# Attention scores from each head's own 32 rows, with one maximum for two heads

**Profile.** One profiled execution on the slowest core, in us unless ns is written; L12 is line 12 of the kernel. 1 busy time (PEld: TensorE's weight loads), 2 busy tenths in 40 slices (PEclk: granted clock), 3 DMA queues, 4 the chain that ended last, 5 costly groups with the idle time before them and its releaser, 6 DMA issues.

```text
span 399.9 us, 8048 instructions
## 1 busy us (share of the span) xinstructions
PE 344.5 (86%) x2423; PEld 259.0 (65%) x2424; DVE 267.1 (67%) x702; ACT 161.6 (40%) x333; POOL 51.3 (13%) x67
## 2 busy tenths in 40 slices
PE   3379999999999999969158999999999999999910
PEld 2277777777777777647035666777767777677610
DVE  4858889898988988846826555555555665555516
ACT  2337777777777777665002112211112212211210
POOL 5000000000000000000030111112212211112200
PEclk9779999999999999997559999999999999999965
DMA  6535544444444441017000101000010010000137
GB/s 213 192 121 175 157 140 136 147 139 142 138 141 138 139 143 28 16 34 298 0 26 5 37 27 29 26 28 26 28 39 26 26 39 26 26 26 26 26 88 258
DMA packets 19483, 34.73 MB, mean 87 GB/s; under 512 B 3616, under 2 KB 13856, under 8 KB 19456
## 3 DMA queue, kind: packets, MB, share of 16 engines
q1 hardware_dynamic: 17584, 29.28, 23.3%
q0 software_dynamic: 1872, 5.11, 4.3%
HBM read 25.59 MB, written 4.59 MB: 75 GB/s over the span
## 4 chain that ended last, share of the span: by engine, by line
PE 77%; DMA 8%; DVE 6%; issue 4%; SPq 2%; ACT 2%; POOL 0%; DVEq 0%; POOLq 0%; ACTq 0%
PE bank L1062 12%; PE ps_qk L1079 11%; PE ps_st L1062 9%; PE bank L882 8%; PE ps_x L898 8%; PE ps_st L891 8%; DMA work_a<-xn_dram,gidx 4%; PE ps_qk L934 4%; PE ps_qk L935 3%; PE ps_st L1071 3%; PE ps_x L1002 2%; PE ps_x L952 2%; PE ps_x L1040 2%; PE ps_x L1052 1%; DMA kz<-ks 1%
## 5 line engine op out<-in xcount | busy, mean ns | idle before, releaser
L614 DVE TENSOR_REDUCE mraw<-bank 128x2 f32<-128x512 f32 x128 | 84.5, 677 | 6.9 <-PE bank L882 6.1
L882 PE MATMUL bank<-kz,qs 128*128 128x256 f32 x256 | 59.1, 326 | 8.8 <-DMA kz<-ks 6.1
L484 ACT ACTIVATE work_a<-ps_st 128x1024 f32<-128x1024 f32 x64 | 62.9, 1023 | 4.3 <-PE ps_st L891 4.3
L1079 PE MATMUL ps_qk<-w_sb,work_a 128*128 (+1 forms) x228 | 56.8, 386 | 1.3 <-issue 0.8
L1062 PE MATMUL bank<-w_sb,work_a 128*128 x152 | 55.2, 488 | 2.6 <-DVE work_a L806 2.1
L882 PEld LDWEIGHTS bank<-kz,qs 128*128 128x128 f32 x256 | 40.5, 193 | 17.4 <-issue 4.2
L1062 PE MATMUL ps_st<-w_sb,work_a 128*128 x152 | 48.1, 458 | 0.0
L773 DVE TENSOR_TENSOR work_b<-cst,pos 128x2048 bf16<-128x2048 f32 x21 | 48.0, 2285 | 0.0
L526 ACT ACTIVATE work_a<-bank 128x352 f32<-128x352 f32 x19 | 8.8, 463 | 91.1 <-PE bank L1062 91.1
L1079 PEld LDWEIGHTS ps_qk<-w_sb,work_a 128*128 128x128 f32 (+1 forms) x228 | 40.4, 190 | 8.1 <-issue 3.7
L891 PE MATMUL ps_st<-q,kz 128*128 128x256 f32 x256 | 38.2, 292 | 0.0
(11 more groups left out here) (129 smaller groups left out, 450.4 us busy)
## 6 DMA issues: line engine op xcount, KB each, us to landing
w_sb<-in_wts SPq DMA_DIRECT2D x28, 544.0 KB, 3.8
kz<-ks SPq DMA_DIRECT2D x128, 32.0 KB, 1.9
w_sb<-in_wts SPq DMA_DIRECT2D x1, 2176.0 KB, 9.5
work_a<-y_dram SPq DMA_DIRECT2D x8, 256.0 KB, 5.2
xn_dram<-cx_sb SPq DMA_DIRECT2D x8, 128.0 KB, 4.1
out<-x_sb SPq DMA_DIRECT2D x8, 128.0 KB, 2.1
x_sb<-in_xin SPq DMA_DIRECT2D x1, 896.0 KB, 7.4
cx_sb<-in_ctx SPq DMA_DIRECT2D x1, 896.0 KB, 6.0
```

The costliest lines, as they stand in the source:

```text
L484: nc.scalar.activation(es[:, c % 2, 2 * pair:2 * pair + 2, :, :].rearrange("p h k q -> p (h k q)"), ps_st[:, 2 * pair:2 * pair + 2, :].rea ...
L614: V.tensor_reduce(mraw[:, v % 2, h, :], turn_bank(v, h)[:].rearrange("p (k f) -> p k f", k=2), AX, ALU.max).then_inc(S["max_done"], 1)
L882: ins = mm(turn_bank(v, h)[:, qc * L:(qc + 1) * L], lhsT=qs[:, v % 4, qc * P:(qc + 1) * P], rhs=kz[:, v % 4, h, :], start=True, stop=True)
L1079: ins = mm(ps_y, lhsT=hT[0:FB[k], j % 2, k, :], rhs=w_sb[0:FB[k], bass.ds(e * EW + UPW + ((j % 2) * 3 + k) * L, L)], start=(j % 2 == 0 and ...
```

**Timings so far.**

| | us |
|---|---|
| median of 3 runs | 401.06 (400.62 to 402.01) |
| the profiled execution, its own time | 401.72 |
| its span in the profile | 399.9 |
| TensorE matmul busy | 344.5 (86%) |
| VectorE busy | 267.1 (67%) |
| ScalarE busy | 161.6 (40%) |
| mean granted TensorE clock | 0.937 |

**Computes.**

```python
x = x + tanh(g_xattn) * attention(layernorm(x), ctx)   # x, ctx: 16 x 64 x 256
x = x + tanh(g_ffn) * experts(layernorm(x))            # 8 experts of 704, the best 2 of each token

def attention(x1, x2):                 # tokens are the 256 columns; 8 heads of 8
    q, k, v = proj(x1.T, Wq, bq), proj(x2.T, Wk, bk), proj(x2.T, Wv, bv)
    attn = softmax(q @ k.T / sqrt(8))  # for each batch and head, 256 x 256
    return (attn @ v).T
```

**Change tried.** The scores take lhsT and rhs from the 32 rows of their own head, so `kz` and its copies go, and `ks` has four slots. Two heads' scores are written to two banks and one reduction takes both. The transposed scores go by 32 rows too. The projection stays on 128 rows. The values projection and the transposed output move from the score banks to the banks of the projection. The normalisation comes one step earlier, so that there is one step less. One matmul of constants into `ps_m`, whose result is overwritten by the next, stands ahead of the turned maxima. Weights are loaded in groups of four parts. In full steps the order of TensorE and of VectorE changes as below.

```diff
-        kz = nc.alloc_sbuf_tensor_at("kz", [P, 4, 4, L], F32R, offset=w_at + (E - 1) * EW * 4)
+        last_at = w_at + (E - 1) * EW * 4
+        qs = nc.alloc_sbuf_tensor_at("qs", [P, 4, L], F32R, offset=last_at)
+        ks = nc.alloc_sbuf_tensor_at("ks", [P, 4, L], F32R, offset=last_at + 16 * L)
+        q2 = nc.alloc_sbuf_tensor_at("q2", [P, 2, L], F32R, offset=last_at + 32 * L)
...
-        bank = [stack.enter_context(nc.psum_tensor(f"bank{i}", [P, 512], F32)) for i in range(2)]
+        ps_s = stack.enter_context(nc.psum_tensor("ps_s", [P, 2, 512], F32))
+        bank = [ps_s[:, i, :] for i in range(2)]
...
-        ps_v = bank[1][:, 0:L]
-        ps_t = bank[0][:, 0:L]
+        ps_v = ps_qk[:, 0, :]
+        ps_t = ps_qk[:, 1, :]
...
-        STEPS_TAIL = range(22, 36)
+        STEPS_TAIL = range(22, 35)
...
-                for h in range(4):
-                    rows = slice(32 * h, 32 * h + 32)
-                    src = ks[rows, c % 2, :].bitcast(F32)
-                    sp.dma_start(kz[rows, slot, h, :].bitcast(F32), src).then_inc(kz_in[slot], 16)
...
+            for part in range(parts):
+                if part % 4 == 0:
+                    sp.wait_ge(S["stacks_done"], part // 2 + 2)
+                sp.dma_start(w_sb[:, part * WP:(part + 1) * WP], wts[part]).then_inc(S["w_in"], 16)
...
-            def maxima(p, v, h):
...
-                V.tensor_reduce(mraw[:, v % 2, h, :], turn_bank(v, h)[:].rearrange("p (k f) -> p k f", k=2),
+            def maxima(p, v, pair):
+
+                reach(dve, "s_done", 16, p, 2 * v + pair + 1)
+                V.tensor_reduce(mraw[:, v % 2, 2 * pair:2 * pair + 2, :], ps_s[:].rearrange("p h (k f) -> p h k f", k=2),
                                 AX, ALU.max).then_inc(S["max_done"], 1)
...
-            def scores(p, v, h):
-
-                reach(pe, "max_done", 32, p, 4 * v + (-1, 0, 2, 1)[h])
-                if h == 0:
-                    k_spread(pe, p, v)
+            def scores(p, v, pair):
+
+                reach(pe, "max_done", 16, p, 2 * v + pair)
+                reach(pe, "stacks_done", 8, p, v + 1)
                 for qc in range(2):
-                    ins = mm(turn_bank(v, h)[:, qc * L:(qc + 1) * L], lhsT=qs[:, v % 4, qc * P:(qc + 1) * P],
-                             rhs=kz[:, v % 4, h, :], start=True, stop=True)
-                ins.then_inc(S["s_done" if h < 3 else "s3_done"], 1)
+                    for i in range(2):
+                        rows = slice(64 * pair + 32 * i, 64 * pair + 32 * i + 32)
+                        ins = mm(ps_s[:, i, qc * L:(qc + 1) * L], lhsT=qs[rows, v % 4, qc * P:(qc + 1) * P],
+                                 rhs=ks[rows, v % 4, :], start=True, stop=True)
+                ins.then_inc(S["s_done"], 1)
 
             def scores_t(p, v, pair):
 
                 reach(pe, "exp_done", 16, p, 2 * v + pair - 1)
-                for h in (2 * pair, 2 * pair + 1):
-                    for kc in range(2):
-                        ins = mm(ps_st[:, h, kc * L:(kc + 1) * L], lhsT=kz[:, v % 4, h, kc * P:(kc + 1) * P],
-                                 rhs=q2[:, v % 2, :], start=True, stop=True)
+                for kc in range(2):
+                    for h in (2 * pair, 2 * pair + 1):
+                        rows = slice(32 * h, 32 * h + 32)
+                        ins = mm(ps_st[:, h, kc * L:(kc + 1) * L], lhsT=ks[rows, v % 4, kc * P:(kc + 1) * P],
+                                 rhs=q2[rows, v % 2, :], start=True, stop=True)
                 ins.then_inc(S["st_done"], 1)
...
                     reach(pe, "q2_done", 8, p, v)
+
+                    if is_unit(c - 1):
+                        mm(ps_m, lhsT=ident, rhs=cst[:, 0:L], start=True, stop=True)
                     mm(ps_m, lhsT=identr[:], rhs=qs[:, v % 4, :], start=True, stop=False)
```

More of the change, by code:

```diff
@@ L233, in build @@
         S = {n: sem(n) for n in names}
-        kz_in = [sem(f"kz_in{r}") for r in range(4)]
         y_in = [sem(f"y_in{t}") for t in range(NT)]
@@ L311, in _ @@
             sp.dma_start(cst[:], consts).then_inc(S["cst_in"], 16)
[L313 to L317, removed]
-                for h in range(4):
-                    rows = slice(32 * h, 32 * h + 32)
-                    src = ks[rows, c % 2, :].bitcast(F32)
-                    sp.dma_start(kz[rows, slot, h, :].bitcast(F32), src).then_inc(kz_in[slot], 16)
[L324 to L332, removed]
-            parts = (E - 1) * W_PARTS
[L335 to L346, removed]
+            rest = cx_sb[:, L:].rearrange("p (t l) -> p t l", l=L)
+            sp.dma_start(rest, cx_v[:, 1:, :]).then_inc(S["cx_in"], 16)
+            parts = (E - 1) * W_PARTS
+            for part in range(parts):
+                if part % 4 == 0:
+                    sp.wait_ge(S["stacks_done"], part // 2 + 2)
+                sp.dma_start(w_sb[:, part * WP:(part + 1) * WP], wts[part]).then_inc(S["w_in"], 16)
             sp.wait_ge(S["st_done"], 2 * NU)
@@ L450, in add_maxima, with exponents @@
                     nc.scalar.copy(q2[:, v % 2, :], ps_m).then_inc(S["q2_done"], 1)
+            def exponents(p, c, pair):
+                reach(act, "st_done", 16, p, 2 * c + pair + 1)
+                if pair == 0:
+                    reach(act, "pv_done", 8, p, c - 1)
+                nc.scalar.activation(
+                    es[:, c % 2, 2 * pair:2 * pair + 2, :, :].rearrange("p h k q -> p (h k q)"),
+                    ps_st[:, 2 * pair:2 * pair + 2, :].rearrange("p h f -> p (h f)"),
+                    ACT.Exp, scale=float(D) ** -0.5).then_inc(S["exp_done"], 1)
             def move_values(p, c):
@@ L478, in step @@
                 if is_unit(c):
[L479 to L489, removed]
+                    exponents(p, c, 0)
                 if is_unit(c - 1):
@@ L498, in step @@
                 add_maxima(p, c)
+                move_values(p, c)
+                if is_unit(c):
+                    exponents(p, c, 1)
                 if c == -2:
@@ L618, in step @@
                 o_v = ps_o.rearrange("p (k h d) -> p k h d", k=2, h=4)
-                tile = (c - 6) // 4
+                turned, summed = (c - 5) // 4, (c - 6) // 4
                 if c == NU:
@@ L628, in step @@
                         layernorm_out(t)
-                if c == NU + 2:
-                    for t in range(NT - 3, NT - 1):
-                        layernorm_out(t)
                 if is_unit(c + 2):
                     maxima(p, c + 2, 0)
-                if is_unit(c - 2):
-                    reach(dve, "oT_done", 8, p, c - 1)
-                    V.reciprocal(rec[:, c % 2, :, :], o_v[:, :, :, D]).then_inc(S["rec_done"], 1)
-                if is_unit(c + 2):
-                    maxima(p, c + 2, 1)
-                if is_unit(c - 2):
-                    v = c - 2
-                    reach(dve, "rec_done", 8, p, v + 1)
-                    half = on[:, (v // 4) % 2, :, (v % 4) * 32:(v % 4) * 32 + 32].rearrange("p k (h d) -> p k h d", d=D)
-                    V.tensor_tensor(half, o_v[:, :, :, 0:D],
-                                    rec[:, v % 2, :, :].unsqueeze(3).broadcast_to([P, 2, 4, D]),
-                                    ALU.mult).then_inc(S["norm_done"], 1)
[L651 to L657, removed]
                 if is_unit(c + 4):
@@ L672, in step @@
                 if is_unit(c + 2):
[L673 to L679, removed]
+                    maxima(p, c + 2, 1)
+                if c % 4 == 1 and is_tile(turned):
+                    reach(dve, "aT_done", 2, p, turned + 1)
+                    if turned == 0:
+                        dve.wait_ge(S["gates_done"], 1)
+                    reach(dve, "x1_kept", 2, p, turned + 1)
+                    V.tensor_scalar(att[:], ps_t, bv_sb, gt[:, 0:1],
+                                    ALU.add, ALU.mult).then_inc(S["att_done"], 1)
+                if is_unit(c - 1):
+                    reach(dve, "oT_done", 8, p, c)
+                    V.reciprocal(rec[:, (c - 1) % 2, :, :], o_v[:, :, :, D]).then_inc(S["rec_done"], 1)
                 if is_unit(c + 2):
@@ L684, in step @@
                     m_v = mraw[:, v % 2, :, :].rearrange("p h k -> p k h")
-                    reach(dve, "max_done", 32, p, 4 * v + 4)
+                    reach(dve, "max_done", 16, p, 2 * v + 2)
                     reach(dve, "mT_done", 8, p, v - 1)
                     V.tensor_copy(cols[:, :, :, 3 * D], m_v).then_inc(S["mxh_done"], 1)
+                if is_unit(c - 1):
+                    v = c - 1
+                    reach(dve, "rec_done", 8, p, v + 1)
+                    half = on[:, (v // 4) % 2, :, (v % 4) * 32:(v % 4) * 32 + 32].rearrange("p k (h d) -> p k h d", d=D)
+                    V.tensor_tensor(half, o_v[:, :, :, 0:D],
+                                    rec[:, v % 2, :, :].unsqueeze(3).broadcast_to([P, 2, 4, D]),
+                                    ALU.mult).then_inc(S["norm_done"], 1)
+                x1 = x_sb[:, summed * L:(summed + 1) * L] if summed == NT - 1 else att[:]
```

(102 more changed lines are left out.)

25 lines of the change are left out of this document (5 added, 20 removed).

**Predicted.** The prediction took TensorE to limit the attention stage, at 4.3 to 4.45 us a unit, with VectorE at 4.0. Sum: 401 - 10 (units) - 4 (copies of k) - 1 (pipeline end) = 386 us, range 373 to 406.

**After the run.** The kernel now needs 4.6% more time.

The changed kernel took 419.41 us, the median of 4 runs (417.7 to 421.61), against 401.08 us (400.62 to 402.01): a ratio of 1.0457, interval 1.0402 to 1.0512. It is 18 us slower, and outside the range that was given. Its profiled execution has a span of 419.5 us at a mean granted clock of 0.906.

What follows compares the result with a forecast made beforehand.

Steps and rivals of the forecast that it cites:

- one saving for every unit: Attention stage, where TensorE limits: each unit 0.3 to 0.45 us less, over 28 units some 10 us.
- 4.3 to 4.45: Attention stage: forecast us per unit with TensorE limiting, bubbles included, against about 4.75 before.
- a rival at 0.23: Attention stage: 32-row matmuls not side by side (409 us), or granted clock falling (costs more); chance of slower 0.23.
- The matmuls of 32 rows do run side by side: Scores and transposed scores on TensorE: paired on different array rows they need half of 3.0 us; 0.9 us saved taken.
- The matmul of constants: TensorE's path in each attention unit: a float32 matmul, 0.45 us added.
- A second term at nothing: TensorE in an attention unit: only 0.9 us saved and 0.45 added are counted, no change to other matmuls.
- The double maximum: VectorE in an attention unit: four 675 ns reductions become two of about 1.2 us, 0.25 us saved, 4.0 left.
- its other work would cover the writing of the scores: VectorE, one pair of score banks: stacks, later small operations, stand between two maxima and cover the writes.
- The start and the end: Start: no copies of k to the spread tile, 4 us saved; end: pipeline one step shorter, 1 us saved.

**Why the prediction was wrong.**

It gave 386 us (373 to 406), faster, and the kernel took 419.41 us, slower by 18 (ratio 1.0457).

**The step that failed: one saving for every unit, "0.3 to 0.45 us less, over 28 units some 10 us".** The prediction took TensorE's work of an average unit, 4.75 us, subtracted what the scores save, and put what the moved tile outputs cost at nothing. But two steps in four carry a job of a tile, and the change moved its output from the score banks to the projection's bank. With the transposed output a step took 6.14 us and with the values projection 5.35, where they took 5.29 and 4.41 before; four steps took 21.05 us instead of 19.53, 5.26 a unit where 4.3 to 4.45 were forecast. The new order is serial: maximum, reading of the output, projection, transposes, and only then VectorE's reciprocal. In it TensorE stood 1.40 us waiting for VectorE, and VectorE 1.44 us for TensorE. **This is the main cause.** With the two outputs back in the score banks, and their jobs behind the output transposes, four steps took 20.03 us, the stretch from unit 5 to unit 32 fell from 145.6 to 135.5 us (before the change 130.25; some 7 of the 10 us by shorter steps, the rest by a clock that did not fall), and the kernel from 419.41 to 412.27 us, with a fastest run of 405.36. The gain is in the step with the transposed output, 6.14 to 5.35 us; that with the values projection still took 5.11. Bank and order changed together in that kernel, so how much each does is open. The prediction read the diff for work and missed what shares a bank.

The projection writes both halves of `ps_qk`, and the kernel makes it wait before either is written, also before the half that does not hold the output. The Trainium skill, PSUM — Partial Sum Buffer, section "PSUM bank collisions raise a hardware error", says that two engines must not touch one bank in the same 32 partitions at the same time, reads included; no run here shows that error.

**The clock was held for a rival at 0.23, and it is the second cause.** The prediction named it and priced it too low. In the change the clock fell for short stretches in the middle: rounds of four units took 21.1 to 21.5 us at full clock and 22.7 and 23.0 with a fall in them, about 1.5 us for each. At the start, 16 to 40 us, it was 0.64 where it had been 0.81. How much it can cost, the parts show: the kernel before with only its scores and transposed scores taken from 32 rows ran from 16 to 290 us, nearly all of its attention stage, at 0.50, 1.2 GHz, and took 523.03 us; with one matmul of constants a unit added it went to 1.00 from 88 us on and took 448.27. In the profile of the kernel with the tile outputs in the score banks the clock fell 2 us after the last stacks, and the last stretch of the stage took 33.6 us; two matmuls of constants in the projection's place kept it at 1.00 and brought 26.4 us (408.89 us in all, which is not below the fastest run without them). The Trainium skill, TensorE: Matmul & The Clock Gate, Part 1, says that "the default state is throttled, and activity releases the throttle". The traces agree that added matmuls bring the clock back; but a TensorE that the profile shows busy for 24.00 of 24.00 us, with the 32-row scores, stayed at 0.50.

**The matmuls of 32 rows do run side by side: right.** In the kernel after, the eight transposed scores and the first four scores go out in 0.68 us, and the other four take 0.44:

```profile
139.10 0.51 PE L852 MATMUL ps_st<-q,ks 32*128 32x256 f32 x6
139.44 0.28 PE L842 MATMUL ps_s<-ks,qs 32*128 32x256 f32 x2
139.45 0.28 PE L852 MATMUL ps_st<-q,ks 32*128 32x256 f32 x2
139.56 0.28 PE L842 MATMUL ps_s<-ks,qs 32*128 32x256 f32 x2
139.78 1.07 PE L859 MATMUL ps_x<-work_a,work_b 128*32 128x256 f32 x16
140.78 0.70 PE L931 MATMUL ps_x<-cst 128*128 128x256 f32 x2
141.12 0.47 PE L932 MATMUL ps_x<-qs,identr 128*128 128x256 f32 x1
...
141.69 0.50 PE L842 MATMUL ps_s<-ks,qs 32*128 32x256 f32 x4
142.13 0.44 PE L945 MATMUL ps_qk<-cst,on 128*128 128x128 f32 x2
```

That is 1.1 us for sixteen. The sixteen of the kernel before took 2.3 us (1.04 for the eight transposed, 0.55, 0.29 and 0.42 for the scores, from each start to the next matmul's). The first twelve of them, in its timeline:

```profile
124.93 1.20 PE L891 MATMUL ps_st<-q,kz 128*128 128x256 f32 x8
125.97 0.63 PE L882 MATMUL bank<-kz,qs 128*128 128x256 f32 x4
126.52 1.07 PE L898 MATMUL ps_x<-work_a,work_b 128*32 128x256 f32 x16
```

1.2 us were saved, where 0.9 were forecast. It needs matmuls on different rows next to each other: in the kernel before with 32-row scores one head at a time, the eight transposed scores took 0.36 us at full clock, but the scores, 1.26 us before, took 1.9.

**The matmul of constants: right in size, misjudged in value.** It holds TensorE for 141.12 - 140.78 = 0.34 us, where 0.45 were forecast. Without it the step without tile work fell to 4.13 us and the time to 415.18, but the clock from 64 to 88 us from 0.93 to 0.79.

**A second term at nothing: what the change does to the other matmuls.** The step without tile work is the one place where the forecast number came true, 4.30 us for "4.3 to 4.45", and that is luck: the forecast was of the average, and this step had taken 4.52 before, so it gained 0.2 us and not 0.3 to 0.45. With 1.2 saved and 0.34 added, TensorE's 4.52 us would leave about 3.7, and TensorE has no wait in this step; the other matmuls hold it 0.6 us longer, from each start to the next. The query projection, which now stands behind 32-row scores, takes 428 ns on average instead of 378 in the kernel before, whose row for 100 to 170 us is:

```profile
L934 PE MATMUL ps_qk<-xn,head_sb 128*128 128x256 f32 x24 | 7.1, 378 | 0.0
```

The Trainium skill, TensorEngine Tiling (Array Packing), section "Key Properties", says that a change of the tiling mode drains TensorE. The 50 ns agree with it, but no run here isolates the cost of one change. The matmul that adds the queries, 468 ns instead of 387, is slower for another reason: in the kernel without the matmul of constants it takes 386 again.

**The double maximum: right.** 1222 ns against the forecast 1.2 us; VectorE's work went down, and it spent the time waiting. That its other work would cover the writing of the scores held in part: from 100 to 170 us it waited 4.9 us for scores ahead of 26 maxima.

**The start and the end: half right.** The first scores came 3.9 us earlier without the copies of k, but at the stacks of unit 5 only 1.9 were left of it: the next scores wait 5.00 us for a maximum, and the clock is 0.50 from 13 to 33 us, before from 15 to 25. The end, forecast 1 us shorter by one step less, is 2.1 us longer, and the routing up to the copy of the logits 3.1 us; in that last piece the transposes and logits of five tiles still have to be done, 1.17 us each at a clock of 0.50, where three were left before. No run tests that piece alone.

**What stays open:** 408.89 us are still 8 more than before. In that kernel's profile the stretch from unit 5 to unit 32 takes 136.6 us, 6.3 more than before, and the clock from 16 to 40 us is 0.63; how much of it the clock at the start holds, and how much the single pair of score banks, wasn't separated. The change also gives ScalarE another order, which no run takes apart. Nor is it shown what triggers the short falls: with three more matmuls of constants in the wait for `att` the steps with the transposed output had none, but two came behind the values projection instead, and the time stayed (418.38 us).

**What to carry to other kernels.**

When a change frees an engine in a pipelined loop, work out every kind of step, and for each output ask which bank it shares and whose reading now stands ahead of whose writing: here the steps without a tile's job became 0.2 us shorter and the two with one 0.9 us longer each. Take a saving from the kind of step that it belongs to, and not from an average. Matmuls on 32 of the rows were quick here when pairs on different rows stood side by side, and the granted clock was lower with them: look at it in every stretch, above all where the full-row matmuls stop, and price a stage at half the clock before trusting the saving.

**What the runs showed of the hardware.**

- With scores and transposed scores on 32 rows in the order of the kernel before, TensorE stayed at 1.2 GHz (0.50) from 16 to 290 us, though the profile had it busy for every microsecond from 40 to 270; one float32 matmul of constants on all rows, 0.35 us in steps of 5.6 to 6.3, was enough to reach and keep 2.4 GHz (1.00 from 88 to 230 us).
- More work on TensorE made a stretch shorter: with two unread matmuls of constants a step at the end of the stage the clock stayed at 1.00, the stretch took 26.4 us instead of 33.6 in the profiled executions, and the spread of four runs went from 10.5 to 2.6 us. The fastest run was not faster (407.43 against 405.36 us).
- Two 32-row matmuls on the same rows, alone between others, held TensorE 0.42 us; twelve in pairs on different rows held it 0.68 us in all.
- One VectorE maximum over 1024 elements took 1222 ns, one over 512 took 675.
